# Second projection in fp32 from a ring of images, and the convolution's result added by VectorE for one image and by ScalarE and GpSimd for the other

**Profile.** How to read it: one execution, slowest core, us unless ns; L and a number is a source line. 1 busy time by engine, 2 the same in 40 slices (tenths; PEclk the granted TensorE clock), 3 DMA queues, 4 the chain that set the end, 5 groups by cost and what they waited for, 6 DMA issues and landing times.

```text
span 2761.6 us, 51572 instructions; the slowest of 8 cores (2743.5 to 2761.6 us)
## 1 busy us (share of the span) xinstructions
PE 2529.8 (92%) x18284; PEld 1067.0 (39%) x18284; DVE 2382.2 (86%) x3492; ACT 1971.0 (71%) x3856; POOL 2196.2 (80%) x1657
## 2 busy tenths in 40 slices
PE   5999999999999999999999999999999999799996
PEld 1333333333333333333333333333333333366664
DVE  4677789999999999999999899998999999788885
ACT  4666667777777777777777777777777776466664
POOL 5677788988988889898898899998999886453444
PEclk9999999999999999999999999999999999899998
DMA  8988776666776666667666666666667652405522
GB/s 204 277 230 239 240 213 175 173 183 187 187 187 188 187 186 180 168 180 187 180 179 182 180 185 177 186 183 179 186 187 187 187 154 91 172 1 188 188 94 95
DMA packets 75017, 492.35 MB, mean 178 GB/s; under 512 B 9820, under 2 KB 11008, under 8 KB 60672
## 3 DMA queue, kind: packets, MB, share of 16 engines
q1 hardware_dynamic: 74760, 488.99, 63.8%
HBM read 437.27 MB, written 51.69 MB: 177 GB/s over the span
## 4 chain that ended last, share of the span: by engine, by line
POOL 57%; PE 24%; issue 15%; DVE 2%; DMA 1%; ACT 0%; POOLq 0%; SPq 0%; DVEq 0%; ACTq 0%
POOL arena L513 20%; POOL arena L341 15%; POOL arena L338 15%; PE banks L1066 6%; PE banks L928 4%; PE banks L1050 3%; PE banks L976 3%; POOL arena L518 2%; POOL arena L507 2%; POOL rstd L497 2%; PE banks L943 2%; PE banks L962 2%; PE banks L1021 2%; PE banks L915 1%; DMA band_dram<-arena 1%
## 5 line engine op out<-in xcount | busy, mean ns | idle before, releaser
L513 POOL TENSOR_TENSOR arena<-arena 128x896 f16<-128x896 f32 x448 | 857.0, 1913 | 36.3 <-ACT arena L615 36.0
L928 PE MATMUL banks<-arena,cw_all 64*128 64x448 f16 x7056 | 748.4, 354 | 50.7 <-DVE arena L747 50.7
L338 POOL TENSOR_TENSOR arena<-arena 128x448 f32<-128x448 f32 x440 | 501.5, 1140 | 287.5 <-ACT arena L589 282.5
L567 ACT ACTIVATE arena<-arena 128x896 f32<-128x896 f32 x448 | 425.3, 949 | 295.9 <-DVE arena L747 216.8
L764 DVE BATCH_NORM_STATS2 arena<-banks 128x6 f32<-128x448 f32 x896 | 517.7, 617 | 3.2 <-PE banks L943 1.9
L747 DVE TENSOR_TENSOR arena<-arena,banks 128x896 f32<-128x896 f32 x448 | 480.1, 1072 | 44.8 <-PE banks L928 26.4
L943 PE MATMUL banks<-arena,wc_h 128*128 128x448 f16 x1792 | 503.2, 363 | 2.9 <-POOL arena L513 2.0
L341 POOL TENSOR_TENSOR arena<-arena 128x448 f32<-128x448 f32 x440 | 501.0, 1139 | 0.0
L928 PEld LDWEIGHTS banks<-arena,cw_all 64*128 64x128 f16 x7056 | 321.1, 95 | 461.3 <-ACT arena L561 114.1
L755 DVE TENSOR_TENSOR arena<-arena,banks 128x896 f32<-128x896 f32 x448 | 483.3, 1079 | 7.9 <-PE banks L915 4.5
L962 PE MATMUL banks<-arena,sel_pair 128*32 128x448 f32 x896 | 429.1, 562 | 25.7 <-DVE arena L341 17.6
(11 more groups left out here) (128 smaller groups left out, 3289.5 us busy)
## 6 DMA issues: line engine op xcount, KB each, us to landing
arena<-x SPq DMA_DIRECT2D x64, 1792.0 KB, 8.7
arena<-x SPq DMA_DIRECT2D x124, 784.0 KB, 12.9
arena<-x SPq DMA_DIRECT2D x64, 1344.0 KB, 13.4
arena<-x SPq DMA_DIRECT2D x132, 448.0 KB, 11.0
arena<-x SPq DMA_DIRECT2D x124, 336.0 KB, 13.4
x_dram<-arena SPq DMA_DIRECT2D x8, 3136.0 KB, 19.6
arena<-x_dram SPq DMA_DIRECT2D x4, 6272.0 KB, 21.2
out_x<-arena SPq DMA_DIRECT2D x4, 6272.0 KB, 19.3
```

What stands on the lines that cost most here:

```text
L338: eng.tensor_tensor(sq_low[:, t.n % 2], sq_low[:, t.n % 2], sq_up, ALU.add).then_inc(s_q, 1)
L513: pool.tensor_tensor(ul[:, t.n % 3], xs[:, t.pair % XSLOTS, :, TN * t.g:TN * (t.g + 1)], uh[:, t.n % 3], ALU.subtract).then_inc(s_ul, 1)
L567: act.activation(x1sq[:, t.n % 2], xs[:, t.pair % XSLOTS, :, TN * t.g:TN * (t.g + 1)], ACT.Square).then_inc(s_sq1, 1)
L928: return pe.matmul(dst, w[half, tap, :], xhl[half, t.n % XHSLOTS, a, :, tap:tap + width], start=first, stop=last)
```

**Old kernel.**

| what | value |
|---|---|
| time, median of 3 runs | 2769.12 us (2765.16 to 2806.09) |
| profiled execution | 2763.74 us, span 2761.6 us |
| spans of the 8 cores | 2743.5 to 2761.6 us, mean clock 0.979 to 0.985 |
| busy share PE / DVE / ACT / POOL | 92% / 86% / 71% / 80% |
| chain that ended last | POOL 57%, PE 24%, issue 15% |
| POOL add, 128x448 fp32 (L338, L341) | 1.14 us |
| POOL operations of the rstd chain (L507, L518, L497), once in 7 steps | 1.14, 1.15, 1.03 us |
| DVE add of the convolution, both images (L747) | 1.07 us |
| DVE clamp of the variance (L726), once in 7 steps | 0.95 us |
| ACT cast of u to fp16, both images (L615) | 0.93 us |
| ACT copy out of PSUM, 128x448 (L574) | 0.52 us |
| a projection (L943) after TensorE had waited for L497 | 1007.83 to 1010.21 us |

**Computes.**

```python
# x: (128, 128, 56, 56) fp32
x = x + conv(layernorm_over_channels(x), conv_W)     # halves of the channels summed, 3 taps, rolled rows
t = tokens(x)                                        # (128, 3136, 128)
u = layernorm_over_channels(t)
z = u @ W.T                                          # the second projection
z = (z - mean(z)) / sqrt(var(z) + eps) * gamma + beta   # mean, var over all images and tokens
y[s] = sigmoid(z[s] + y[s - 1] @ V.T)                # along the tokens
out = x + y
```

**Patch.**

- The projection of z takes u itself, in fp32, with one product for each image instead of three fp16 products. The cast to `uh` (ScalarE) and the subtraction to `ul` (GpSimd) are gone, and LAG_Z and LAG_STATS fall from 28 to 27.
- The convolution's result: VectorE adds image 0 to x; for image 1 ScalarE copies it from PSUM to `cv`, and GpSimd adds `cv` to x one tick later.
- The clamp of the variance goes from VectorE to GpSimd, and the small operations of the rstd chain stand elsewhere in the ticks of ScalarE and GpSimd.
- The images sit in a ring of 23 steps instead of three slots of seven; loads and stores that pass its end are split in two.

```diff
-LAG_SQ1 = 14
+LAG_ADD = 14
+LAG_SQ1 = 15
-LAG_ULOW = 26
-LAG_Z = 28
-LAG_STATS = 28
+LAG_Z = 27
+LAG_STATS = 27
+XRING = 23
...
+        def x_step(t):
+            return xs[:, :, t.n % XRING, :]
...
 # GpSimd, tick(j): in this order now
+                if n is not None and at == 1:
+                    pool.wait_ge(s_norm, (n - 1) * NSTEPS + 1)
+                    pool.tensor_tensor(newton, newton, var[0:64, :], ALU.mult).then_inc(s_norm, 1)
+                if n is not None and at == 2:
+                    pool.wait_ge(s_norm, (n - 1) * NSTEPS + 3)
+                    pool.tensor_tensor(newton, newton, est, ALU.mult).then_inc(s_norm, 1)
                 if n is not None and at == 3:
-                    at_least(pool, s_ul, min(j - LAG_ULOW, STEPS))
                     pool.wait_ge(s_fold, min(j, STEPS))
...
+                t = Step(j, LAG_ADD)
+                if t.live:
+                    pool.wait_ge(s_cv, t.n + 1)
...
+                    v = x_step(t)[:, 1]
+                    pool.tensor_tensor(v, v, cv[:, t.n % 2], ALU.add).then_inc(s_x1p, 1)
                 t = Step(j, 0)
                 if t.live and t.n >= FILL:
...
                     join_and_fold(pool, t)
-                t = Step(j, LAG_ULOW)
-                if t.live:
-                    pool.wait_ge(s_uh, t.n + 1)
-                    at_least(pool, s_z, 2 * (t.n - 2))
-                    pool.tensor_tensor(ul[:, t.n % 3], xs[:, t.pair % XSLOTS, :, TN * t.g:TN * (t.g + 1)],
-                                       uh[:, t.n % 3], ALU.subtract).then_inc(s_ul, 1)
+                if n is not None and at == 0:
+                    pool.wait_ge(s_sub, 2 * n)
+                    pool.tensor_scalar(var[0:64, :], var[0:64, :], 0.0, epsc[:, 0:1], ALU.max, ALU.add).then_inc(s_var, 1)
...
 # ScalarE, tick(j), ahead of the wrap copy
+                t = Step(j, LAG_ADD)
+                if t.live:
+                    act.wait_ge(s_conv, t.n + 1)
+                    at_least(act, s_x1p, t.n - 1)
+                    act.copy(cv[:, t.n % 2], cbank[:, 1, 0:TN]).then_inc(s_cv, 1)
 # ScalarE: the parts at == 1, 2, 3 of the rstd chain now stand ahead of the squares of Step(j, 0)
...
-                    act.copy(uh[:, t.n % 3], xs[:, t.pair % XSLOTS, :, TN * t.g:TN * (t.g + 1)]).then_inc(s_uh, 1)
...
 # VectorE, add_conv
-                v = xs[:, t.pair % XSLOTS, :, TN * t.g:TN * (t.g + 1)]
-                dve.tensor_tensor(v, v, cbank[:, :, 0:TN], ALU.add).then_inc(s_x1, 1)
+                v = x_step(t)[:, 0]
+                dve.tensor_tensor(v, v, cbank[:, 0, 0:TN], ALU.add).then_inc(s_x1, 1)
...
 # TensorE
                 pe.wait_ge(s_wrap, t.n + 1)
                 at_least(pe, s_x1, t.n)
+                at_least(pe, s_cv, t.n)
...
             def project_z(t, i):
-                pe.wait_ge(s_ul, t.n + 1)
+                pe.wait_ge(s_u, t.n + 1)
                 at_least(pe, s_bn, 2 * (t.n - 1) + i + 1)
-                high, low = uh[:, t.n % 3, i], ul[:, t.n % 3, i]
-                for k, (w, v) in enumerate([(wc_h, high), (wc_h, low), (wc_l, high)]):
-                    last = pe.matmul(zbank[i][:, 0:TN], w[:, :], v, start=(k == 0), stop=(k == 2))
-                last.then_inc(s_z, 1)
+                pe.matmul(zbank[i][:, 0:TN], wc_t[:, :], x_step(t)[:, i], start=True, stop=True).then_inc(s_z, 1)
```

More of the change, by code:

```diff
@@ L63 @@
 PREP_TICK = 9
-XSLOTS, PLSLOTS, PUSLOTS = 3, 3, 2
+PLSLOTS, PUSLOTS = 3, 2
 XPART = 3
+XRING = 23
+XSEMS = 4
 RSCALE = 32.0
@@ L105, in pairs_loaded, with ring_runs, images_loaded, x1_stored @@
     return len(range(pair % slots, pair + 1, slots)) - len(range(pair % slots, PIECED, slots))
+def ring_runs(first, last):
+    runs = []
+    while first < last:
+        end = min(last, first - first % XRING + XRING)
+        runs.append((first, end))
+        first = end
+    return runs
+def images_loaded(pair, k):
+    a, b = ((0, XPART), (XPART, TPI))[k]
+    return 16 * sum(len(ring_runs(TPI * p + a, TPI * p + b)) for p in range(pair % XSEMS, pair + 1, XSEMS))
+def x1_stored(pairs):
+    return 16 * sum(len(ring_runs(TPI * p, TPI * (p + 1))) for p in range(pairs))
 class Step:
@@ L159, in metaformer_layer @@
         upper = carve(PUSLOTS * TOK).rearrange("p (s t) -> p s t", s=PUSLOTS)
-        xs = carve(XSLOTS * 2 * TOK).rearrange("p (s i t) -> p s i t", s=XSLOTS, i=2)
+        xs = carve(XRING * 2 * TN).rearrange("p (i s t) -> p i s t", i=2, t=TN)
         sq_low = carve(2 * TN).rearrange("p (k t) -> p k t", k=2)
@@ L164, in metaformer_layer @@
         x1sq = carve(2 * 2 * TN).rearrange("p (k i t) -> p k i t", k=2, i=2)
+        cv = carve(2 * TN).rearrange("p (k t) -> p k t", k=2)
         zstat = carve(AGG * TPI * 2 * 6).rearrange("p (n k) -> p n k", k=6)
@@ L175, in metaformer_layer @@
         xhl = carve(XHSLOTS * 2 * ROWS * PADW // 2).bitcast(F16).rearrange("p (k a r w) -> p k a r w", k=XHSLOTS, a=2, w=PADW)
-        uh = carve(3 * 2 * TN // 2).bitcast(F16).rearrange("p (k i t) -> p k i t", k=3, i=2)
-        ul = carve(3 * 2 * TN // 2).bitcast(F16).rearrange("p (k i t) -> p k i t", k=3, i=2)
-        XS1 = (PLSLOTS * (H + 1) + PUSLOTS * H) * W + 2 * TOK
+        XS = (PLSLOTS * (H + 1) + PUSLOTS * H) * W
         taken[0] = 0
@@ L189, in group_rstd @@
             return carve(GROUP * TOK // 2).bitcast(F16).rearrange("p (b s t) -> p b s t", b=GROUP, t=SEG)
[L191 to L196, removed]
+        chunk, rg = [group_tokens()], [group_rstd()]
+        RG_SLOTS = -(-(taken[0] - XS) // TN)
+        assert GROUP * TOK <= XS < taken[0] and RG_SLOTS < STEPS % XRING
+        rg.append(group_rstd())
+        chunk.append(group_tokens())
         xr = carve(CHAINS * BT * COLS).rearrange("p (h n) -> p h n", h=CHAINS)
@@ L223, in metaformer_layer @@
         cw_mean = sb("cw_mean", [128, TAPS])
-        wc_h = sb("wc_h", [128, 128], F16)
-        wc_l = sb("wc_l", [128, 128], F16)
+        wc_t = sb("wc_t", [128, 128])
         center = sb("center", [128, 128])
@@ L265, in metaformer_layer @@
         s_up = [sem(f"upper_loaded{i}") for i in range(PUSLOTS)]
-        s_x = [[sem(f"images{k}_loaded{i}") for i in range(XSLOTS)] for k in range(2)]
+        s_x = [[sem(f"images{k}_loaded{i}") for i in range(XSEMS)] for k in range(2)]
         s_sq = sem("squares_ready")
@@ L284, in metaformer_layer @@
         s_x1 = sem("x1_ready")
+        s_cv = sem("conv_evicted")
+        s_x1p = sem("x1_second_image_ready")
         s_sq1 = sem("x1_square_ready")
@@ L288, in metaformer_layer @@
         s_u = sem("u_ready")
-        s_uh = sem("u_high_ready")
-        s_ul = sem("u_low_ready")
         s_z = sem("z_ready")
@@ L364, in load_images @@
             def load_images(p, first, last):
[L366 to L369, removed]
+                at_least(sp, s_z, 2 * (TPI * p + last - XRING))
+                for a, b in ring_runs(TPI * p + first, TPI * p + last):
+                    sp.dma_start(xs[:, :, a % XRING:(b - 1) % XRING + 1, :].rearrange("p i s t -> p i (s t)"),
+                                 pair_tokens(p)[:, :, TN * (a - TPI * p):TN * (b - TPI * p)].rearrange("b c t -> c b t")
+                                 ).then_inc(s_x[first // XPART][p % XSEMS], 16)
             def store_x1(p):
                 sp.wait_ge(s_x1, (p + 1) * TPI)
-                sp.dma_start(x1_dram[2 * p:2 * p + 2].rearrange("b c t -> c b t"),
-                             xs[:, p % XSLOTS]).then_inc(s_x1st, 16)
+                sp.wait_ge(s_x1p, (p + 1) * TPI)
+                for a, b in ring_runs(TPI * p, TPI * (p + 1)):
+                    sp.dma_start(x1_dram[2 * p:2 * p + 2, :, TN * (a - TPI * p):TN * (b - TPI * p)].rearrange("b c t -> c b t"),
+                                 xs[:, :, a % XRING:(b - 1) % XRING + 1, :].rearrange("p i s t -> p i (s t)")
+                                 ).then_inc(s_x1st, 16)
             def store_rstd(p):
@@ L413, in _ @@
                     events.append((TPI * (p - PUSLOTS + 1), load_upper, (p,)))
-                events.append((TPI * (p - XSLOTS) + XPART + LAG_ULOW, load_images, (p, 0, XPART)))
-                events.append((TPI * (p - XSLOTS + 1) + LAG_ULOW, load_images, (p, XPART, TPI)))
+                events.append((TPI * p + XPART - XRING + LAG_Z, load_images, (p, 0, XPART)))
+                events.append((TPI * (p + 1) - XRING + LAG_Z, load_images, (p, XPART, TPI)))
                 if p < OWN_PAIRS:
-                    events.append((TPI * (p + 1) + LAG_CONV, store_x1, (p,)))
+                    events.append((TPI * (p + 1) + LAG_ADD, store_x1, (p,)))
                     events.append((TPI * p + LAG_U, store_rstd, (p,)))
@@ L429, in load_group_rstd @@
                              rstd_dram[:, q * GROUP:(q + 1) * GROUP]).then_inc(s_rg[q % 2], 16)
-            sp.wait_ge(s_x1st, 16 * OWN_PAIRS)
+            sp.wait_ge(s_x1st, x1_stored(OWN_PAIRS))
             for i in range(2):
@@ L436, in _ @@
             load_group_tokens(0)
```

(76 more changed lines are left out.)

**Outcome.** Slower: a run takes 6.2% more time than it did.

The kernel after the change takes 2967.22 us (median of four runs, 2948.05 to 3194.21), the kernel before 2787.61 us (median of four runs, 2765.16 to 2956.81). The ratio is 1.062, with a 95% interval from 1.041 to 1.083: slower by about 6%. In the profiled execution (2956.24 us) two cores had a lower clock over part of the run; the other six took 2903 to 2908 us, against 2744 to 2762 us before.

What follows compares the result with a forecast made beforehand. TensorE was to bound the convolution stage at 4.53 + 0.35 = 4.88 us a step, 0.17 us under 5.05; over 448 steps 76 us, so 2769 - 76 = 2693 us. Predicted: 2690 us, between 2640 and 2770.

Steps and rivals of the forecast that it cites:

- The step that failed: Convolution stage: GpSimd's step falls from about 4.7 to about 4.1 us, VectorE and ScalarE also below TensorE, rstd chain early.
- TensorE's tick: TensorE's step in the convolution stage: 4.53 us unheld plus 0.35 us for the fp32 projection, 4.88 us.
- The slower clock: TensorE's projection after its 1.94 us wait, once in seven steps: 2.38 instead of 1.23 us, expected to go.
- the 0.52 us a step: Convolution stage: 5.05 us a step against TensorE's 4.53 us, mostly from the rstd wait and slow projection.
- The gain: Each of 448 steps falls from 5.05 to 4.88 us, 0.17 us less, 76 us in all.
- The alternative that the prediction named: Rstd chain stays late; 0.35 us comes on top of 5.05 us: about 2926 us; slower had chance 0.11.
- The rival: Experiments' theory on TensorE's fp32 projection: it costs the time, 2850 us or more, ratio over 1.03; no chance given.

**Why the prediction was wrong.**

The main cause, outright: the change moves one small operation, the clamp of the variance, from VectorE to the end of GpSimd's tick, and ScalarE's Ln, last in ScalarE's tick, waits for it. The next convolution waits in turn for a small copy that ScalarE makes after Ln. Done alone in the kernel before, that move made it 6.3% slower (2937.0 against 2763.4 us). In the changed kernel, with the clamp moved up by two operations in GpSimd's tick and all else kept, the time fell from 2967.2 to 2723.5 us, 1.4% under the kernel before.

- The step that failed: all three helping engines end their work well below TensorE's time per step, "so the rstd chain should be done before TensorE asks, and wait and slow clock go" (the rstd chain is the row of small operations, once in seven steps, that turns a pair's variance into its rstd). The prediction compared the load of GpSimd per step (4.1 us) with TensorE's tick (4.9 us) and took the slack as proof that the chain would be early. The load did fall. But in a round of the trace after, the clamp's input is ready at 1022.14 us and the clamp begins at 1024.89 us, because in program order it follows two operations that wait for ScalarE's last squares. It then takes 1.78 us, so Ln starts 4.1 us after ScalarE was free; in the kernel before, Ln had waited 1.8 us for the clamp on VectorE. TensorE's old wait of 1.9 us, for the last piece of the chain, did go; a new one of 2.35 us came ahead of the convolution.
- The slower clock was counted too often. The prediction read one case before the change, in which the projection after the 1.94 us wait took 2.38 instead of 1.23 us, as what happens in every seven steps. Of the 39 such waits between 700 and 2100 us, 12 were followed by the slow projection and 27 by one of 1.23 us. Part of the 0.52 us a step that the prediction put down to this wait was another one, of 0.9 us ahead of the convolution, for VectorE's addition. The forecast of the time did not use this split. After the change the 18 products behind the 2.35 us wait took 3.40 us in 19 of 37 cases and 1.90 us in the others, so wait and slow clock cost 3.85 us where both came, and on average 37.57 - 34.30 = 3.27 us in seven steps (34.30 us is what seven steps took with the clamp moved up, where TensorE never stood still). The Trainium skill, "TensorE: Matmul & The Clock Gate", section "HAM oscillation — how this bites in real kernels", describes a clock that drops after idle gaps and so makes a wait cost more than its length; this trace agrees for those 19 waits, with 1.50 us of slow products behind 2.35 us of wait, and not for the other 18.
- The prediction saw the clamp only as load ("with the clamp of the variance its step falls to about 4.1 us"). It did not ask who waits for it.
- TensorE's tick was right: 4.88 us foretold, 4.90 us measured. It rests on the fp32 projection, foretold with 1.5 to 1.6 us for both images as four "passes", which are four records of the profile, two for each product. The Trainium skill, "FP8 and Floating Point Precision", section "TensorE Precision Notes", gives true fp32 as four passes through the array. By that, an estimate for two products of 448 columns is 2 x 4 x 448 columns at 2.4 GHz, 1.49 us; this trace agrees within a tenth, with 1.60 us from the projection's start to the next product's.
- The gain, put at 0.17 us in each of 448 steps, was mis-sized. The eight pairs of images that the core itself finishes have more column sums and are bound by TensorE already before the change, so there seven steps go from 41.80 to 44.44 us: 8 x 2.64 = 21 us lost. On the other 56 pairs the best case, with the clamp moved up in GpSimd's tick, is 35.52 to 34.30 us: 56 x 1.22 = 68 us gained. The difference is 47 us, against the 76 us predicted; 40 us were measured with the clamp moved up (2763.7 to 2723.5 us). So the predicted 2690 us would not have come even without the clamp's wait, though such a time would have lain in the predicted range, 2640 to 2770 us.
- The alternative that the prediction named gave 2926 us, near the 2967 us measured (undisturbed cores 2903 to 2908 us), and a slower kernel had been given 0.11. But its mechanism was another. It named a chain that stays late because ScalarE and GpSimd, which it passes by turns, now also handle the convolution's result. With the clamp moved alone, and nothing of the convolution's result on ScalarE or GpSimd, the kernel took 2937.0 us; with that work kept and the clamp moved up, 2723.5 us. It had right that operations of the chain wait for each other across the two engines; that the figure came near is luck.
- The rival, that the fp32 projection costs the time, is refuted: with it and the ring kept, and the clamp and the whole addition back on VectorE, the kernel took 2740.6 us, 0.8% less than before. The split addition depends on the clamp's place. With the clamp on VectorE the kernel is 40 us slower with the split (2781.0) than without it (2740.6); with the split and the clamp ahead of GpSimd's folds it took 2723.5 us. No run had the clamp ahead of the folds without the split, so what the split itself is worth there stays open.

**What to carry to other kernels.**

Before moving an operation to an engine with slack, write down three instants for the tick in which it runs: when its input is ready, when that engine's queue reaches it in program order, and where the engine that waits for its result stands in its own tick. A blocked engine delays all that stands behind the wait, so put the producer ahead of work that waits for others, or the consumer behind work that others need. And where a kernel has stretches with different extra work, find the limit of each one: a price on the bound engine is paid in full in the stretch where it was bound already.

**What the runs showed of the hardware.**

The clamp on VectorE, an fp32 operation with one tensor input from SBUF to SBUF (64x448), took 0.95 us in the kernel before and 1.37 us in the changed kernel with the clamp put back. In both, and also with the clamp and the whole addition on VectorE (0.95 us), it ended 0.24 to 0.25 us after the end of GpSimd's second operation on the squares and folds, in each of the 39 or 40 instances per kernel between 700 and 2100 us (for instance that operation to 1012.11 us, clamp to 1012.36 us, in the kernel with the clamp put back). So most of its recorded time is waiting for GpSimd's operation, and how long it looks depends on how much earlier it was issued. The Trainium skill, "SBUF — State Buffer", section "SBUF: two separate sides", says that VectorE in a two-port mode and GpSimd lock a shared pair of ports for a whole instruction, and that the other blocks. The Trainium skill, "VectorE: DVE Perf Modes", section "Mode 2×_2P — use both read ports for one tensor", names such one-source operations in SBUF as the ones that use it. The traces agree. The other direction shows too: in the kernel before, GpSimd's subtraction that was next in line while the clamp ran was recorded with 2.03 to 2.06 us, against 1.91 us on average.

On GpSimd itself the clamp, with two scalar operations on 64x448 elements, took 1.78 us, and an fp32 operation on two tensors of the same size 1.13 us: one tensor input fewer did not make it cheaper. What the second scalar operation costs there was not tried.

The longer TensorE had stood still, the more often the products behind the wait ran at the lower of its two clocks (1.2 instead of 2.4 GHz, granted clock 0.50). Between 700 and 2100 us on core 2 it was none of 39 waits of 0.8 us (clamp back on VectorE), 12 of 39 of 1.9 us (kernel before), 19 of 37 of 2.3 us (changed kernel) and 34 of 37 of 3.9 us (clamp moved alone). What decides it between two waits of the same length stays open.
